# Dense LayerNorm statistics: three tiles of moments side by side, combined by five 128x12 operations

## The diff under test

`bn_stats` leaves for a row of 128 two groups of (count, mean, count x variance), one of its even and one of its odd elements. Before, `bn_aggr` made mean and variance of them, row by row. Now the three tiles' statistics lie side by side in one buffer of 12 rows, and element-wise operations on 128x12 make twice the mean (`SUM2`) and 128 times the variance (`VAR`); factors of 0.5 and 1/128 go into the operations that use them. Stage 0 gets one more 128x4 operation (`UM`), since its scaling of u needs the mean itself.

```diff
-            for g in range(G):
-                last = dve.bn_stats(BN["u"][:, s1 % 2, g, :], UU[s1][:, g, :])
+                last = dve.bn_stats(BNB[:, n % 2, G + g, :], UU[s1][:, g, :])
...
         if not scaled_by_act(ph) and ok2:
+            dve.tensor_scalar(UM[:, 0:G], SUM2[:, (n - 1) % 4, G:2 * G], 0.5, None, ALU.mult).then_inc(d_um, 1)
+            dve.wait_ge(d_um, d2 + 1)
             for g in range(G):
-                last = dve.scalar_tensor_tensor(UU[s2][:, g, :], UU[s2][:, g, :], MV["u"][:, s2, g, 0:1],
+                last = dve.scalar_tensor_tensor(UU[s2][:, g, :], UU[s2][:, g, :], UM[:, g:g + 1],
                                                 g2b[:, :], ALU.subtract, ALU.mult)
             last.then_inc(d_t, 1)
         if ok0 or ok1 or ok3:
-            dve.wait_ge(d_bn, d0 + 1)
-        if ok0:
-            for g in range(G):
-                last = dve.bn_aggr(MV["x"][:, s0, g, :], BN["x"][:, s0 % 2, g, :])
-            last.then_inc(d_agx, 1)
...
-        if ok0:
-            dve.wait_ge(d_agx, d0 + 1)
-            dve.tensor_scalar(SM["nm1"][:, s0, :], MV["x"][:, s0, :, 0], -1.0, None, ALU.mult).then_inc(d_nm1, 1)
+            dve.wait_ge(d_bn, n + 1)
+            bn = BNB[:, n % 2, part, :]
+            dve.tensor_tensor(DIF[:, part], bn[:, :, 1], bn[:, :, 4], ALU.subtract)
+            dve.tensor_tensor(SUM2[:, n % 4, part], bn[:, :, 1], bn[:, :, 4], ALU.add).then_inc(d_sums, 1)
+            dve.tensor_tensor(SQS[:, part], bn[:, :, 2], bn[:, :, 5], ALU.add)
+            dve.wait_ge(d_sums, n + 1)
+            dve.scalar_tensor_tensor(QS[:, part], DIF[:, part], F / 4.0, DIF[:, part], ALU.mult, ALU.mult).then_inc(d_dif, 1)
+            if ok0:
+                dve.tensor_scalar(SM["nm1"][:, s0, :], SUM2[:, n % 4, 0:G], -0.5, None, ALU.mult).then_inc(d_nm1, 1)
+            dve.wait_ge(d_dif, n + 1)
+            dve.tensor_tensor(VAR[:, n % 4, part], QS[:, part], SQS[:, part], ALU.add).then_inc(d_var, 1)
         if not scaled_by_act(ph) and ok2:
             rstd2()
         if ok1:
-            dve.wait_ge(d_agu, d1 + 1)
-            dve.scalar_tensor_tensor(SM["s2"][:, s1, :], MV["x"][:, s1, :, 1], EPS, MV["u"][:, s1, :, 1],
+            dve.wait_ge(d_var, n + 1)
+            dve.scalar_tensor_tensor(SM["s2"][:, s1, :], VAR[:, (n - 1) % 4, 0:G], EPS, VAR[:, n % 4, G:2 * G],
                                      ALU.mult, ALU.add).then_inc(d_s2, 1)
```

More of the change, by code:

```diff
@@ L142, in program @@
     IT = sb("IT", [P, 8], F32)
-    MV = {n: sb(f"MV{n}", [P, 4, G, 2], F32) for n in "xu3z"}
-    BN = {n: sb(f"BN{n}", [P, 2, G, 6], F32) for n in "xu3z"}
+    MV = {n: sb(f"MV{n}", [P, 4, G, 2], F32) for n in "z"}
+    BN = {n: sb(f"BN{n}", [P, 2, G, 6], F32) for n in "z"}
+    BNB = sb("BNB", [P, 2, 3 * G, 6], F32)
+    SUM2, VAR = (sb(n, [P, 4, 3 * G], F32) for n in ("SUM2", "VAR"))
+    DIF, SQS, QS, UM = (sb(n, [P, 3 * G], F32) for n in ("DIF", "SQS", "QS", "UM"))
     SM = {n: sb(f"SM{n}", [P, 4, G], F32) for n in ("nm1", "s2", "sd2", "r2", "nm3", "sg", "r3", "sd5", "r5", "ss5", "nm2")}
@@ L416, in program @@
     d_ld = [lasting(f"dense_x_loaded{i}") for i in range(4)]
-    (d_bn, d_sq, d_agx, d_agu, d_ag3, d_nm1, d_u, d_s2, d_sd2, d_r2, d_t, d_xb, d_x3,
+    (d_bn, d_sq, d_sums, d_dif, d_var, d_um, d_nm1, d_u, d_s2, d_sd2, d_r2, d_t, d_xb, d_x3,
      d_nm3, d_u3, d_sg, d_pt, d_ut, d_q, d_r3, d_xh, d_sd5, d_r5, d_o, d_out) = (lasting(f"dense_{n}") for n in
-        ("stats", "q_squares", "x_moments", "u_moments", "x3_moments",
+        ("stats", "q_squares", "sums_of_halves", "squared_differences", "variances", "u_means",
          "neg_mean1", "u", "var2", "std2", "rstd2", "t", "xb", "x3", "neg_mean3", "u3", "std3", "transposed",
@@ L486, in dense_dve_first @@
         ok4, d4, s4, q4 = at(ph, j, 4, k)
+        n = NCH * ph + j + 4 * k
+        part = slice(0 if ok0 else G if ok1 else 2 * G, 3 * G if ok3 else 2 * G if ok1 else G)
         def rstd2():
@@ L513, in dense_dve_first @@
             for g in range(G):
-                last = dve.bn_stats(BN["x"][:, s0 % 2, g, :], X[s0][:, g, 0:F])
+                last = dve.bn_stats(BNB[:, n % 2, g, :], X[s0][:, g, 0:F])
         if scaled_by_act(ph) and ok2:
@@ L524, in dense_dve_first @@
             dve.wait_ge(d_r2, d2 + 1)
-            dve.scalar_tensor_tensor(SM["nm2"][:, s2, :], MV["u"][:, s2, :, 0], -1.0, SM["r2"][:, s2, :],
+            dve.scalar_tensor_tensor(SM["nm2"][:, s2, :], SUM2[:, (n - 1) % 4, G:2 * G], -0.5, SM["r2"][:, s2, :],
                                      ALU.mult, ALU.mult).then_inc(d_nm2[ph], 1)
@@ L529, in dense_dve_first @@
             for g in range(G):
-                last = dve.bn_stats(BN["3"][:, s3 % 2, g, :], X3[s3][:, g, :])
+                last = dve.bn_stats(BNB[:, n % 2, 2 * G + g, :], X3[s3][:, g, :])
         if ok0 or ok1 or ok3:
@@ L534, in dense_dve_first @@
             dve.wait_ge(d_r3, d4 + 1)
-            dve.scalar_tensor_tensor(SM["nm3"][:, s4, :], MV["3"][:, s4, :, 0], -1.0, SM["r3"][:, s4, :],
+            dve.scalar_tensor_tensor(SM["nm3"][:, s4, :], SUM2[:, (n - 1) % 4, 2 * G:3 * G], -0.5, SM["r3"][:, s4, :],
                                      ALU.mult, ALU.mult).then_inc(d_nm3, 1)
@@ L544, in dense_dve_first @@
         if ok0 or ok1 or ok3:
-            dve.wait_ge(d_bn, d0 + 1)
-        if ok0:
-            for g in range(G):
-                last = dve.bn_aggr(MV["x"][:, s0, g, :], BN["x"][:, s0 % 2, g, :])
-            last.then_inc(d_agx, 1)
-        if ok1:
-            for g in range(G):
[L552 to L557, removed]
-        if ok0:
-            dve.wait_ge(d_agx, d0 + 1)
-            dve.tensor_scalar(SM["nm1"][:, s0, :], MV["x"][:, s0, :, 0], -1.0, None, ALU.mult).then_inc(d_nm1, 1)
+            dve.wait_ge(d_bn, n + 1)
[9 more added lines that the diff above has]
+            dve.tensor_tensor(VAR[:, n % 4, part], QS[:, part], SQS[:, part], ALU.add).then_inc(d_var, 1)
         if not scaled_by_act(ph) and ok2:
@@ L678, in dense_act_rest @@
         if ok3:
-            act.wait_ge(d_ag3, d3 + 1)
-            act.activation(SM["sg"][:, s3, :], MV["3"][:, s3, :, 1], ACT.Sqrt, bias=epsc[:, 0:1]).then_inc(d_sg, 1)
+            act.wait_ge(d_var, d3 + 4)
+            act.activation(SM["sg"][:, s3, :], VAR[:, (d3 + 3) % 4, 2 * G:3 * G], ACT.Sqrt, scale=1.0 / F, bias=epsc[:, 0:1]).then_inc(d_sg, 1)
         if ok5:
@@ L688, in dense_act_rest @@
             act.wait_ge(d_s2, d1 + 1)
-            act.activation(SM["sd2"][:, s1, :], SM["s2"][:, s1, :], ACT.Sqrt, bias=epsc[:, 1:2]).then_inc(d_sd2, 1)
+            act.activation(SM["sd2"][:, s1, :], SM["s2"][:, s1, :], ACT.Sqrt, scale=1.0 / F, bias=epsc[:, 1:2]).then_inc(d_sd2, 1)
         if ok5:
```

## What the kernel has to compute

```python
def _layernorm(x, axis=-1, eps=1e-05):
    m = jnp.mean(x, axis=axis, keepdims=True)
    v = jnp.var(x, axis=axis, keepdims=True)
    return (x - m) / jnp.sqrt(v + eps)
...
h = jnp.maximum(_layernorm(x, axis=-1), 0.0)
x = x + _L2_gnn_ref(h, edge_index, edge_type_8, ...)   # its last line is a layernorm with gamma, beta
h = jnp.maximum(_layernorm(x, axis=-1), 0.0)
x = x + _L3_gnn_ref(h, edge_index, ...)                # its rows pass two more layernorms
```

## Baseline

| what | value |
|---|---|
| time, median of 3 runs | 3986.57 us (3982.47 to 3986.75) |
| profiled execution, its own time | 3987.35 us |
| span in its profile | 3985.6 us |
| busy, share of the span | DVE 76%, PE 70%, POOL 64%, ACT 55% |
| DVE busy in 1022:1470 (stage 0) | 420.16 of 448.00 us |
| DVE busy in 1560:1960 (stage 1) | 392.97 of 400.00 us |
| DVE busy in 1974:2388 (stage 2) | 394.04 of 414.00 us |
| DVE busy in 2440:3110 (stage 3) | 657.68 of 670.00 us |
| granted TensorE clock, those four stretches | 0.97, 0.83, 0.78, 0.96 |
| the twelve `bn_aggr` (lines 548, 552, 556), busy over the run | 72.3 + 67.7 + 67.7 us |

### Profiler output for the unedited kernel

One profiled execution on the slowest core, in us unless ns is written; L12 is line 12 of the kernel. 1 busy time (PEld: TensorE's weight loads), 2 busy tenths in 40 slices (PEclk: granted clock), 3 DMA queues, 4 the chain that ended last, 5 costly groups with the idle time before them and its releaser, 6 DMA issues. The chain is left out here.

```text
span 3985.6 us, 48159 instructions
## 1 busy us (share of the span) xinstructions
PE 2801.5 (70%) x8712; PEld 1347.0 (34%) x8712; DVE 3014.2 (76%) x11838; ACT 2179.3 (55%) x6749; POOL 2539.9 (64%) x2318
## 2 busy tenths in 40 slices
PE   1565651554699983666677777888888599379997
PEld 1222220211244431444344443444444333134443
DVE  3344435666599987999899998999999433589997
ACT  0222220122488873888788885777777455123333
POOL 1777770566567752666677776777777477147777
PEclk9888885555799996888777788999999699689998
DMA  2999992777455543766655544555555255289996
GB/s 72 266 280 276 276 274 94 188 192 186 113 160 163 163 146 95 214 211 210 183 156 153 156 140 138 160 160 161 163 162 162 74 164 160 85 274 327 326 325 228
DMA packets 742417, 741.12 MB, mean 186 GB/s; under 512 B 98065, under 2 KB 530610, under 8 KB 742116
## 3 DMA queue, kind: packets, MB, share of 16 engines
q1 hardware_dynamic: 698212, 650.88, 53.2%
q0 software_dynamic: 43904, 87.17, 8.8%
HBM read 486.78 MB, written 254.11 MB: 186 GB/s over the span
## 5 line engine op out<-in xcount | busy, mean ns | idle before, releaser
L707 PE MATMUL Q<-WW,U3T 128*128 128x256 f32 x1568 | 490.1, 467 | 0.0
L773 POOL DMA_INDIRECT ARENA<-T,IDX x392 | 390.2, 995 | 127.3 <-issue 103.9
L606 POOL TENSOR_TENSOR X<-X,be2b 128x512 f32<-128x512 f32 x196 | 237.0, 1209 | 266.3 <-ACT UU L676 176.4
L707 PEld LDWEIGHTS Q<-WW,U3T 128*128 128x128 f32 x1568 | 343.7, 230 | 151.2 <-issue 98.5
L887 DVE TENSOR_TENSOR X<-X,c0b 128x512 f32<-128x512 f32 x196 | 136.1, 695 | 298.1 <-DMA X<-in_x_dram 296.7
L1539 POOL DMA_INDIRECT T<-ARENA,ENDN x196 | 196.9, 1004 | 210.2 <-DVE ARENA L1481 154.4
L643 ACT ACTIVATE U<-X,SMnm,SMr 128x128 f32<-128x128 f32 x784 | 320.4, 481 | 0.0
L901 DVE BATCH_NORM_STATS2 STS<-ARENA 128x6 f32<-128x128 f32 x784 | 169.5, 279 | 166.5 <-DMA ARENA<-T,IDX 166.5
L773 POOL DMA_INDIRECT ARENA<-in_x_dram,SRC x196 | 203.7, 1039 | 143.1 <-POOLq L98 77.3
L1712 PE MATMUL BK<-ARENA,W2T 128*128 128x512 f32 x392 | 220.8, 669 | 103.8 <-DVE ARENA L1830 103.8
L965 PE MATMUL BK<-ident,ARENA 128*128 128x128 f32 x588 | 105.0, 308 | 260.3 <-DMA ARENA<-in_x_dram,GDST 227.9
(11 more groups left out here) (267 smaller groups left out, 7867.9 us busy)
## 6 DMA issues: line engine op xcount, KB each, us to landing
ARENA<-AL SPq DMA_DIRECT2D x296, 256.0 KB
T<-X SPq DMA_DIRECT2D x196, 258.0 KB, 3.6
ARENA<-T SPq DMA_DIRECT2D x196, 258.0 KB
X<-T SPq DMA_DIRECT2D x196, 258.0 KB
T<-X SPq DMA_DIRECT2D x196, 256.0 KB, 3.1
X<-in_x_dram SPq DMA_DIRECT2D x195, 256.0 KB, 5.8
out_dram<-O SPq DMA_DIRECT2D x195, 256.0 KB, 2.7
T<-ARENA SPq DMA_DIRECT2D x98, 258.0 KB
```

The costliest lines, as they stand in the source:

```text
L606: pool.tensor_tensor(x, x, be2b[:, :].unsqueeze(1).broadcast_to([P, G, F]), ALU.add).then_inc(d_xb, 1)
L707: last = te.matmul(Q[:, g, :], U3T[s5 % 2][:, g * P:(g + 1) * P], WW3[:, :], start=False, stop=g % 2 == 1)
L773: pool.indirect_dma_start(out=SR[b][:, g, :], out_offset=None, in_=source, in_offset=bass.IndirectOffsetOnAxis(ap=index[:, c * G + g:c * G ...
```

## Timing with the edit

The kernel now needs 6.2% more time.

| | before | after |
|---|---|---|
| time, median | 3986.66 us (3982.47 to 4003.86, 4 runs) | 4236.72 us (4228.05 to 4241.31, 4 runs) |
| ratio, 95% interval | | 1.0617 [1.0594, 1.0641] |
| span of the profiled execution | 3985.6 us | 4235.8 us |

A forecast was written before the change was run, and what follows sets the result against it. The prediction took DVE to bound all four stages touched. From 3986 us it added 85 for waits on POOL in stages 1 and 3 and took off 5 for stage 0: near 4066 us, range 3975 to 4135.

The forecast's parts named there:

- DVE bounds all four stages: All four stages the change touches: DVE is busy 94 to 98% of each, so its list's gains or losses count.
- The new group is the shorter one when alone, 0.75 us against 1.32: Stage 1, taken alone: new operations about 0.75 us; the aggregations, negated mean and variance for u 1.32 us.
- The group waits for both POOL operations and ends 1.45 us later: Stage 1: two-input operations let POOL's second operation in; the group ends near 1906.1 instead of 1904.69.
- The text's own end, 1906.1: Stage 1: forecast end of the new group, after both POOL operations (the second ends at 1905.83), instead of 1904.69.
- The loss is 1.45 us per iteration in stage 1, 1.1 in stage 3, and two thirds of the product, 85 us: Stages 1 and 3: 49 x 2.55 = 125 us lost at most, of which 85 us was taken.
- The discount of a third: Stages 1 and 3: 125 us cut to 85 for iterations where POOL is late or only its first operation is awaited.
- Stage 0 (1022 to 1470 us in the trace before) has no such overlap and gains 5 us: Stage 0: no POOL overlap with the group, so about 0.1 us gained per iteration, 5 us.
- Stage 2 gains nothing: Stage 2: no gain, since DVE then waits for ACT.
- The other side: small operations slip between POOL's: Three stages: small operations slip between POOL's, saving 0.3 us per iteration, about 3945 us; chance of faster 0.13.

## Review

### Why the prediction was wrong: the right wait, priced too low

**The main cause.** In two of the four stages of dense work, 1 and 3, POOL runs a pair of tensor operations of 1.27 us each, and the first starts 0.03 us ahead of the place where DVE had its twelve aggregations. These have one input and ran beside it. The operations that replace them have two inputs in SBUF, and a DVE operation with two is held until the POOL operation under way has ended: the first sum was on record for 1.27 us instead of 0.17, the third for 1.26. This and what it shifted cost 142 us in stage 1 (second half of layer 1, 1560 to 1960 us in the trace before) and 64 in stage 3 (the relations, 2440 to 3110), of 250 us in all. Shown by three runs: the same operations ahead of POOL's pair instead of beside it took 4082 us instead of 4237, and the group 0.80 us instead of 3.04 (37 of these 154 us came back in a stage that the edit doesn't touch); one useless 128x12 sum of two tiles added to the kernel before cost 126 us (ratio 1.0308 [1.0287, 1.0330]); one useless reduction of one tile in the same place couldn't be told from none (1.0012 [0.9993, 1.0031]). The other 40 us or so of the 250 were lost in stage 0, and why is shown only in part.

The Trainium skill, SBUF — State Buffer, section "Who interferes with whom", states this: "A DVE instruction with two SBUF inputs contends with a GpSimd instruction that reads SBUF", and one with at most one input outside the two-port modes doesn't. The traces agree, 1.26 us for the added operation with two inputs and 0.17 for the one with one; they agree also for the copy, which that section has among the operations that can contend (1.05 us for 0.14).

Point by point:

- *DVE bounds all four stages.* Held for the two stages that lost most: it was busy for 197 to 199 of every 200 us there.
- *The new group is the shorter one when alone, 0.75 us against 1.32.* The first number was about right (0.80 us to the next line's start), the second was not what it had to be compared with: 0.30 us of the 1.32 was a wait for POOL. Undisturbed and in one place the aggregations take 0.94 us and the new group 0.80.
- *The group waits for both POOL operations and ends 1.45 us later.* Held in mechanism: the end of its last operation went from 1.35 to 3.06 us behind the start of POOL's first, 1.7 us more. (The text's own end, 1906.1, is 1.41 us behind 1904.69, not 1.45.)
- *The loss is 1.45 us per iteration in stage 1, 1.1 in stage 3, and two thirds of the product, 85 us.* This is the step that failed. In stage 1 an iteration went from 8.12 to 11.22 us on the mean, a loss of 3.1 us for the 1.45 forecast. In the pair of iterations compared line by line the group costs 1.79 us (3.04 for 1.25 to the next line's start), a copy 0.92 and a sum 0.56; copy and sum are further down DVE's list and untouched by the change, and POOL's next pair now meets them. The sum of the forecast had no term for these two. The three make 3.27 us; a part of the difference is DVE's former wait for ACT, 3.7 us over the stage, which is gone. In stage 3 an iteration went from 14.13 to 15.53 us in the median, 1.4 for the 1.1 forecast: 1.71 for the group less 0.31 for a later sum that POOL no longer holds. The discount of a third had no row behind it: the first and the third sum lasted 1.26 to 1.27 us in the median of both stages. Together 206 us were lost where the text had 85; without its discount it would have had 125, and 4106 us for the kernel, still 131 short.
- *Stage 0 (1022 to 1470 us in the trace before) has no such overlap and gains 5 us.* Failed: it lost 40. It was true of the new group alone, whose 0.20 us gain the extra 128x4 operation for u's mean took back (0.19). But in the kernel before, POOL's pair started 0.06 to 0.2 us behind a two-input sum of indices in 17 of 49 iterations: a near miss. With the change it once started 0.09 us ahead, and the engines fell into a pattern in which POOL's pair holds four other two-input operations of DVE (3.08 us for 1.14), 11.1 us per iteration instead of 9.15. The stage's own code doesn't settle which pattern comes: the kernel whose new group was moved in stages 1 and 3 alone has the same code in stage 0, kept out of the slow pattern until the last two iterations and took 453.6 us there. What drives the drift is not shown. Making the negated mean later changed nothing (4235 us). Moving the sum of indices 0.8 us forward, next to another two-input operation, made it worse (4264 us): POOL's pair met the two there, and the slow pattern began at 1127 us instead of 1256.
- *Stage 2 gains nothing.* Held: 415.7 us for 411.1. DVE waited for ACT there, 26 us in all and 15 before.
- *The other side: small operations slip between POOL's.* One did, SUM2, directly behind a held one; the next was held again.

### What to carry to other kernels

Count a DVE operation's SBUF inputs before replacing it, and look at what POOL does at that moment: twelve single-input instructions were cheaper beside POOL than five with two inputs, of which two were held for a whole POOL operation each. A wait that is found by every iteration is paid by every iteration; give it no discount unless a row shows iterations that escape, and follow POOL's next operations down DVE's list, since a two-input operation or a copy that they land on is held too. In a list that two engines walk side by side, a gap of 0.1 us between a two-input operation and POOL's start is a risk: small shifts can close it.

### What the runs showed of the hardware that was not expected

- A held operation isn't charged as idle time: it is on record as busy from the moment it stands ready, so that a sum of twelve elements reads as 1.27 us and DVE's busy time rose by 254 us with 1310 instructions fewer.
- When POOL's operation ends with another of its own queued, the held DVE operation goes first, and one directly behind it goes too (0.17 us); a third, 0.09 us later, is held for the whole of POOL's next operation (1.26 us). POOL's second is then on record for 1.31 us instead of 1.27. The hold works the other way too: in stage 1 of the kernel with the useless 128x12 sum, a 128x512 sum of DVE that had itself been held went ahead of POOL's next operation, and this was on record for 1.72 us instead of 1.27 in nearly every iteration.
- A DVE `tensor_tensor` with one input in SBUF and one in PSUM isn't held: 0.69 us each time in the 47 iterations in which it started 0.14 to 0.24 us behind a POOL operation's start.
- DVE, ACT and POOL can run the same code of a stage in either of two patterns for dozens of iterations, 9.15 or 11.1 us long, depending on which of DVE's operations POOL's pair falls on: single-input statistics, or the four with two inputs that then take 3.08 us instead of 1.14.
